# Openings of three stages waited for part by part, taps copied by ScalarE, and a last batch finished tile by tile

**Trace summary.** The page is one execution under the profiler, slowest core; times in us unless marked ns, Lnnn a source line. Parts: engine busy times, 40 slices in busy tenths (PEclk is TensorE's granted clock), DMA queues, the critical chain, the costliest instruction groups (busy, mean ns, idle before and its releaser), DMA issues. The chain is left out here.

```text
span 5111.1 us, 74776 instructions
## 1 busy us (share of the span) xinstructions
PE 4759.1 (93%) x23400; PEld 3559.3 (70%) x23400; DVE 4378.2 (86%) x7661; ACT 3613.4 (71%) x7804; POOL 2396.3 (47%) x1637
## 2 busy tenths in 40 slices
PE   7999899999999999699999699999999999999997
PEld 6888788888888888476767466556555655555654
DVE  4334399999999999599999799999999999999998
ACT  3333388888888888333434398888888988898987
POOL 1000000000000000334433288998989898989897
PEclk9999999999999999799999799999999999999999
DMA  5665543343333433334434344444444435354534
GB/s 189 214 214 190 169 98 88 96 98 85 98 97 86 100 95 88 118 111 142 133 127 130 104 132 148 133 150 149 150 147 148 152 130 167 130 167 133 165 133 136
DMA packets 471081, 682.56 MB, mean 134 GB/s; under 512 B 99873, under 2 KB 230945, under 8 KB 470690
## 3 DMA queue, kind: packets, MB, share of 16 engines
q1 hardware_dynamic: 470690, 677.79, 43.0%
HBM read 476.33 MB, written 201.33 MB: 133 GB/s over the span
## 5 line engine op out<-in xcount | busy, mean ns | idle before, releaser
L1807 PE MATMUL p_bank<-p_g_h,p_win 128*128 128x512 f32 (+1 forms) x3328 | 1418.1, 426 | 114.3 <-DVE p_total L1722 83.7
L1807 PE MATMUL p_bank<-p_g_l,p_win 128*128 128x512 f32 (+1 forms) x3328 | 1316.8, 396 | 0.0
L1537 POOL TENSOR_TENSOR p_total<-p_total,p_bent 128x512 f32<-128x512 f32 x800 | 1132.4, 1426 | 168.7 <-ACT p_bent L1610 168.7
L1807 PEld LDWEIGHTS p_bank<-p_g_h,p_win 128*128 128x128 f32 (+1 forms) x3328 | 630.9, 190 | 472.2 <-issue 277.9
L1527 POOL TENSOR_TENSOR p_g_l<-p_full,p_g_h 128x512 fp32r<-128x512 f32 (+1 forms) x416 | 713.8, 1716 | 79.4 <-ACT p_g_h L1571 72.8
L613 DVE TENSOR_REDUCE p_nmax<-p_score 128x1 f32<-128x1024 f32 x512 | 624.8, 1220 | 122.0 <-PE p_score L492 122.0
L430 POOL TENSOR_TENSOR p_res<-p_folded,p_rinv 128x256 f32<-128x256 f32 x128 | 78.7, 615 | 1387.5 <-DVE p_rinv L633 1386.6
L580 ACT ACTIVATE p_e_h<-p_turned 128x512 fp32r<-128x512 f32 x1024 | 556.7, 597 | 232.5 <-PE p_turned L504 232.2
L1807 PEld LDWEIGHTS p_bank<-p_g_l,p_win 128*128 128x128 f32 (+1 forms) x3328 | 633.6, 190 | 102.3
L620 DVE TENSOR_TENSOR p_e_l<-p_turned,p_e_h 128x512 fp32r<-128x512 f32 x1024 | 655.7, 682 | 11.1 <-ACT p_e_h L580 2.1
L570 ACT ACTIVATE p_expd<-p_score,p_nmax 128x1024 f32<-128x1024 f32 x512 | 574.4, 1122 | 10.9 <-DVE p_nmax L613 10.9
(11 more groups left out here) (190 smaller groups left out, 8135.7 us busy)
## 6 DMA issues: line engine op xcount, KB each, us to landing
p_win<-chosen SPq DMA_DIRECT2D x416, 256.0 KB, 2.8
p_win<-chosen SPq DMA_DIRECT2D x416, 192.0 KB, 3.1
p_f_win<-feat_rows SPq DMA_DIRECT2D x208, 256.0 KB, 3.7
p_f_win<-feat_rows SPq DMA_DIRECT2D x208, 192.0 KB, 4.1
p_x_tok<-in_x SPq DMA_DIRECT2D x16, 2048.0 KB, 9.4
qk_hi<-p_qk_out SPq DMA_DIRECT2D x64, 512.0 KB, 2.7
qk_lo<-p_qk_out SPq DMA_DIRECT2D x64, 512.0 KB, 3.6
v_split<-p_v_out SPq DMA_DIRECT2D x64, 512.0 KB, 3.2
```

The costliest lines, as they stand in the source:

```text
L1537: pool.tensor_tensor(row, row, bent[:, g, j - 1, :], ALU.add).then_inc(pool_added, 1)
L1807: ins = pe.matmul(bank[:, g, j, :], win[rows, v % 2, c, t * P:(t + 1) * P], gg[rows, v % 2, c, :], start=c == 0 and part == 0, stop=c == 1 ...
```

**Timings so far.**

| what | us |
|---|---|
| median of three runs (range) | 5117.13 (5116.3 to 5118.24) |
| the profiled execution: time, span | 5113.18, 5111.1 |
| busy TensorE, VectorE, ScalarE, GpSimd | 4759.1, 4378.2, 3613.4, 2396.3 |
| first product of the projections starts, its second product ends | 36.99, 44.12 |
| first product of the mixing starts | 2092.78 |
| first product of the convolution starts, first statistics | 2912.41, 2919.01 |
| last row tile written by VectorE starts | 5105.70 |

**Task.**

```
x = x + L0(_gn(x))
    qkv = x @ w_qkv                       # 8 batches of 1024 tokens, 512 channels
    out = softmax(q * SCALE @ k) @ v      # per head, over channels-first tokens
    y = out @ w_out + b_out; y = (y - mean) * rsqrt(var + eps) * gamma + beta
x = x + L1(_gn(x))
    A = norm @ diag(W) @ norm.T ; top = argmax of A in each of 32 frames
    y = conv over 7 frames of top features + conv_b      # 26 positions
    ln = layernorm(y) * ln_gamma + ln_beta
    out = mean over positions of where(ln >= 0, ln, 0.01 * ln)
```

**Change tried.** In the projections' first batch VectorE makes the low parts of the first half of x, between the low parts of the weights, and TensorE waits for each part ahead of the matmul that reads it. In the mixing the weights are loaded first and split first, on a semaphore of their own, and VectorE makes the low parts of the first batch. In the convolution the transposed taps are copied early, ScalarE copies the spread taps out of PSUM, and the reciprocal moves behind the first two windows. At the end each row tile is finished when its own sums are there.

```diff
...
             def stage(s, b, last):
-                if s == SPLIT:
+                if s == SPLIT and b > 0:
                     for k in range(KC):
                         pool.wait_ge(hi_x, b * 2 * KC + k + 1)
                         pool.tensor_tensor(x_l[:, k, half(0)], x_ch[:, k, half(0)],
...
+            def weights_low(parts):
+                for k in parts:
+                    dve.wait_ge(w_high, k + 1)
+                    dve.tensor_tensor(w_l[:, k, :], w_raw[:, k, :], w_h[:, k, :].bitcast(F32),
+                                      ALU.subtract).then_inc(w_low, 1)
...
                 if s == NORM + KC and last is None:
+
+                    weights_low(range(KC // 2))
                     for k in range(KC):
-                        dve.wait_ge(w_high, k + 1)
-                        dve.tensor_tensor(w_l[:, k, :], w_raw[:, k, :], w_h[:, k, :].bitcast(F32),
-                                          ALU.subtract).then_inc(w_low, 1)
+                        dve.wait_ge(hi_x, k + 1)
+                        dve.tensor_tensor(x_l[:, k, half(0)], x_ch[:, k, half(0)],
+                                          x_h[:, k, half(0)].bitcast(F32), ALU.subtract).then_inc(lo_first, 1)
+                    weights_low(range(KC // 2, KC))
...
-                if q == 0:
-                    pe.wait_ge(w_low, KC)
+                if q == 0 and b > 0:
                     pe.wait_ge(lo_first, b * KC + KC)
-                if q == 1:
+                if q == 1 and b > 0:
                     pe.wait_ge(lo_second, b * KC + KC)
                 pe.wait_ge(lo_done, b * TILES + q + 1)
                 for n, (w, xx) in enumerate(((w_h, x_h), (w_h, x_l), (w_l, x_h))):
                     for k in range(KC):
+                        if b == 0 and q < 2:
+
+                            if n == 0:
+                                pe.wait_ge(w_high, k + 1)
+                                pe.wait_ge(hi_x, q * KC + k + 1)
+                            if n == 1:
+                                pe.wait_ge((lo_first, lo_second)[q], k + 1)
+                            if n == 2:
+                                pe.wait_ge(w_low, k + 1)
...
+            sp.dma_start(w_raw, w_out.rearrange("(k p) c -> p k c", p=P)).then_inc(w_loaded, 16)
             load_o(0)
-            sp.dma_start(w_raw, w_out.rearrange("(k p) c -> p k c", p=P)).then_inc(c_loaded, 16)
...
-            for k in range(KC):
-                low_part(0, k)
-            pool.wait_ge(c_loaded, 16 * 5)
+
+            pool.wait_ge(c_loaded, 16 * 4)
+            pool.wait_ge(o_low, KC)
...
+            act.wait_ge(w_loaded, 16)
+            for k in range(KC):
+                act.activation(w_h[:, k, :], w_raw[:, k, :], ACT.Copy).then_inc(w_high, 1)
             for k in range(KC):
                 high_part(0, k)
-            act.wait_ge(c_loaded, 16 * 5)
-            for k in range(KC):
-                act.activation(w_h[:, k, :], w_raw[:, k, :], ACT.Copy).then_inc(w_high, 1)
+            act.wait_ge(c_loaded, 16 * 4)
...
+            for k in range(KC):
+                dve.wait_ge(o_high, k + 1)
+                dve.tensor_tensor(o_l[:, k, :], o_l[:, k, :].bitcast(F32), o_h[:, k, :].bitcast(F32),
+                                  ALU.subtract).then_inc(o_low, 1)
...
+            act.wait_ge(taps_full, 1)
+            for c in range(2):
+                act.activation(taps[:, c, :], bank[:, 0, 1 + c, :], ACT.Copy).then_inc(taps_ready, 1)
...
+            dve.wait_ge(w_turned, 1)
+            done(dve.tensor_copy(w_t[0:KS, :], bank[0:KS, 0, 0, :]))
             done(dve.tensor_reduce(b_col[96:97, 0:1], b_row[96:97, :], AX.X, ALU.add))
...
-            dve.wait_ge(w_turned, 1)
-            done(dve.tensor_copy(w_t[0:KS, :], bank[0:KS, 0, 0, :]))
-            done(dve.reciprocal(shift[:], size[:]))
-            done(dve.tensor_tensor(shift[:], shift[:], bet[:], ALU.mult))
-            dve.wait_ge(taps_full, 1)
-            done(dve.tensor_copy(taps[:], bank[:, 0, 1:3, :]))
...
+                if w == 0:
+                    dve.wait_ge(taps_ready, c + 1)
...
+            done(dve.reciprocal(shift[:], size[:]))
+            done(dve.tensor_tensor(shift[:], shift[:], bet[:], ALU.mult))
             done(dve.tensor_copy(shift_h[:], shift[:]))
...
+            before = adds_until(STEPS - 1) - 4
+
+            def finish(n, g, j):
+                t = g * BANKS + j
+                if j in BY_DVE:
+                    dve.wait_ge(dve_added, before + DVE_AT[g, j])
+                else:
+                    dve.wait_ge(pool_added, before + POOL_AT[g, j])
+                dve.tensor_tensor(total[:, 1, t, :], total[:, 1, t, :], gain[:], ALU.mult).then_inc(gained, 1)
+                dve.wait_ge(gained, NT * (B - 1) + n + 1)
+                dve.wait_ge(mid_loaded, 16 * B)
+                dve.tensor_tensor(mid[:, t, :], mid[:, t, :], total[:, 1, t, :], ALU.add).then_inc(finished, 1)
+
+            finish(0, 0, 0)
+            finish(1, 0, 3)
             for j in BY_DVE:
                 add(STEPS - 1, 1, j)
-            dve.wait_ge(pool_added, 4 * (TO - 1) * B)
-            for t in range(NT):
...
+            for n, j in enumerate(BY_POOL):
+                finish(2 + n, 0, j)
+            for n, j in enumerate((0, 3, 2, 1)):
+                finish(4 + n, 1, j)
...
-            pe.wait_ge(setup, 8)
+            pe.wait_ge(setup, 3)
...
-            pe.wait_ge(setup, 14)
+            pe.wait_ge(setup, 11)
+            pe.wait_ge(taps_ready, 2)
```

More of the change, by code:

```diff
@@ L722, in mixing_phase @@
         c_loaded = sem("c_loaded")
+        w_loaded = sem("w_loaded")
         w_high = sem("w_high")
@@ L1121, in choose @@
                                       ALU.is_equal).then_inc(hot_done, 1)
-            dve.wait_ge(c_loaded, 16 * 5)
+            dve.wait_ge(c_loaded, 16 * 4)
             for b in ROUNDS:
@@ L1424, in convolution_phase @@
         taps_full = sem("taps_full")
+        taps_ready = sem("taps_ready")
         bias_high = sem("bias_high")
@@ L1613, in _ @@
             act.wait_ge(ones_done, 4)
-            act.wait_ge(setup, 5)
+            act.wait_ge(setup, 6)
             for k in range(2):
                 act.activation(g_h[96:97, k, 1, :], b_row[96:97, :], ACT.Copy).then_inc(bias_high, 1)
+            act.wait_ge(taps_full, 1)
+            for c in range(2):
+                act.activation(taps[:, c, :], bank[:, 0, 1 + c, :], ACT.Copy).then_inc(taps_ready, 1)
             for w in range(2):
```

**Forecast.** Nothing in the repeated steps gets shorter; four once-run delays count where the waiting engine sets what follows. They sum to 14.8 us: 5117.1 - 14.8 = 5102.3, predicted 5102 us, range 5096 to 5109.

**After the run.** Change in run time: -0.3%.

The changed kernel takes 5100.91 us (median of 11 runs, 5097.28 to 5107.67) against 5117.13 us before (median of 11 runs, 5113.66 to 5120.23). The ratio is 0.997 with a 95% interval of 0.9961 to 0.998: 16.2 us less, with the interval from 10 to 20 us. The profiled pair differs by less, 5111.1 against 5100.6 us of span, since the profiled run of before, at 5113.18 us, lies 4 us under its median.

A forecast was written before the change was run, and what follows sets the result against it.

The forecast's parts named there:

- the four terms: Delays at the openings of the first, third and fourth stage and the last batch's end: 7.3, 3.4, 1.5 and 2.6 us.
- Projections, 7.3 us forecast: Opening of the first stage: product 1 ends near 36.4 instead of 44.1 us; 7.3 us taken off, kept afterwards.
- The step that held: Projections: TensorE is dense after the opening, so the 7.3 us gained there is kept.
- The fear that a TensorE with gaps would warm later: Projections' opening: TensorE with gaps may warm later, so 7.3 us was taken off, a little less than the difference.
- Mixing, 3.4 us forecast: Third stage's opening: weights loaded first, activations' low parts end near 2089.3 against TensorE's start at 2092.78, 3.4 us.
- Convolution, 1.5 us forecast: Fourth stage's opening: first tap product some 5 us earlier, but only the 1.22 us copy really leaves VectorE; 1.5 us.
- the reciprocal was only postponed: Convolution's opening: reciprocal (3.35 us) and its product move ahead of the first statistics, where VectorE is still late.
- The step that failed: Convolution: VectorE stays the late engine before the first statistics, so the gain is what leaves it, 1.5 us.
- End, 2.6 us forecast: Last batch's end: two of eight pairs of 0.69 us operations move into VectorE's idle time, 2.6 us.
- GpSimd's additions as a possible brake: Last batch's end: GpSimd's additions may slow the two pairs moved into VectorE's idle time; term 2.6 us.
- the sum of 14.8 us: Whole kernel: 14.8 us from projections, mixing, convolution and end, taken off 5117.1 to give 5102.3 us.

**Why the time was as predicted, and two of the four terms were not.**

The main cause of the gain is the opening of the projections. There the first products waited for GpSimd's four subtractions of 128 x 512 (11.0 us); VectorE does them in 2.5 us, and TensorE starts on the parts that are ready. With that part of the change alone the kernel took 5104.71 us against 5114.53, 9.8 us less by the medians (ratio 0.9978, 0.997 to 0.9987, which is 6.6 to 15 us); with all the rest but not that, 5111.44 us, 3.1 us less (0.9994, 0.9985 to 1.0003). The first stage is 594.7 to 595.9 us long in the five traces with it, and 602.8 and 604.5 us in the two without.

The whole, forecast at 5102 us, came out at 5100.91. Point by point:

- *Projections, 7.3 us forecast.* Right: the last group of the second product began 7.8 us earlier and the stage ended 7.8 us earlier. The step that held is that TensorE is dense after this opening, so what it gains there is kept. The fear that a TensorE with gaps would warm later cost nothing that can be seen: the four matmuls of that last group took 1.09 us, and 1.07 before.
- *Mixing, 3.4 us forecast.* The opening itself was right: the first product came 16.7 us after the stage began instead of 20.8, 4.1 us earlier. Missed was what the moved wait does to ScalarE. Its wait for the constants used to be consumed by the splitting of the weights; now it stands next to the wait for the first variance, so that the table load of the square root was held back with it and its 1.28 us came onto the path of the first batch. With that wait moved to a later place the load stood 31 us ahead of the root again. The Trainium skill, page "ScalarE: Activation LUTs", section "What ACT_TABLE_LOAD costs", has about 1283 ns for a load, which the trace's 1.28 us confirm; of the further drain of some 1380 ns that the section adds there is no sign here, the root starting 1.29 us after the load, and the measurement decides. What remained, 2.8 us, is there in the trace up to the store of the last batch's rows (697.2 us into the stage instead of 700.0). Then 1.4 us of it were lost in unchanged code, at a granted clock of 0.91 and 0.75 in two stretches of 10 us where the trace before has 1.00 and 0.83. That part is chance: in another run with the same mixing code, the one with the last batch finished in one loop as before, the clock was 1.00 and 0.83 there. The same code spreads by more than that: unchanged, the mixing took 816.2 us in one run and 812.1 in another, 3.7 us of it by which of VectorE and GpSimd came first in one pair of operations (2.1 us) and by sixteen matmuls (8.83 and 7.23 us, so 1.6 us).
- *Convolution, 1.5 us forecast.* Wrong: the stage is 2222.9 us long before and after. The forecast was right that the reciprocal was only postponed, and the first statistics did come 2.4 us earlier counted from the stage's start. The step that failed is that it stopped there. TensorE, started 4.6 us earlier counted from the stage's start, ran out of work, waited 3.5 us for VectorE, was granted 0.50 of its clock afterwards, and its matmuls took 0.63 instead of 0.40 us; on the third step 0.3 of the 2.4 us were left. In that other run, which has the same opening, the matmuls fell to 0.63 us only 1.6 us after the wait, and 1.8 us were left there. With the reciprocal put back ahead of the tap products the first convolution started 4.0 us later, and the stage was 1.0 us longer, less than the spread of the traces with the changed opening (2221.2 to 2223.4 us).
- *End, 2.6 us forecast.* Wrong, and it is the clearest miss: from the last reciprocal to the end it takes 20.25 us instead of 20.0, and with the last batch finished in one loop as before, the rest of the change kept, 20.1 us. The forecast named GpSimd's additions as a possible brake but charged almost nothing for it. The four early operations took 1.34 to 1.75 us each instead of 0.69, 6.4 us together, GpSimd's four additions 6.27 instead of 4.94 us, and VectorE's own last additions, which needed only 1.3 us, had to stand behind them until 5086.71. The Trainium skill, page "SBUF — State Buffer", section "SBUF: two separate sides", says that a VectorE operation with two inputs in SBUF and a GpSimd operation that reads SBUF take one shared port pair in turn, each for its whole length. The trace agrees as to which operations are slowed: the early pairs read two SBUF tiles, while the additions that read PSUM, beside the same GpSimd additions in the kernel before, took 1.28 us for two. As to the length it shows less: strictly in turn, the eight operations would need 4.94 + 4 x 0.69 = 7.7 us, and they took 6.8 (5079.97 to 5086.78).

So the sum of 14.8 us was near the measured 16.2 with two of its terms worth nothing, and that it came so near is in part luck. The trace pair, stage by stage, accounts for 10.5 us: 7.8 projections, 1.3 attention (unchanged code, chance), 1.4 mixing, nothing in the convolution. The rest lies between the profiled runs and the medians: the profiled run before took 5113.18 us where the median is 5117.13, the one after 5102.35 where it is 5100.91. An interval of 10 to 20 us holds both numbers. What stays open is how much of the difference between the 9.8 us of the projections alone and the 16.2 us of the whole is real: the trace has 2.8 us for the mixing's opening, but the mixing was not timed alone, and the two intervals, 6.6 to 15 us and 10 to 20, overlap.

**What to carry to other kernels.**

Look first for the stage whose busiest engine is dense after the opening: time won there is kept, as the 7.8 us of the projections were. Where the engine that starts early only runs into another that is late, the start is worth what the late engine is relieved of, and an idle TensorE may pay for the gap with its clock. Work moved into an engine's idle time is free only if it doesn't use what the engine being waited for is using: VectorE operations on two SBUF tiles beside GpSimd additions slowed both here. And when a wait is moved, look at what it now stands next to; two waits ahead of a function with another table can hold the table load back too.

**What the runs showed of the hardware that was not expected.**

- One pair of operations in unchanged code went either way: VectorE 2.83 us and GpSimd 2.39 us in one run, VectorE 0.74 us and GpSimd 7.64 us in another. In the second case the batch was 2.1 us faster there, as VectorE was on the path.
- Attention's code was the same in all seven kernels, and its stage took 1467.5 to 1469.3 us. In the kernel before, the last of the opening's matmuls to take 0.63 us began 17 us after the stage did (619.73 us), in the changed kernel 12 us (606.78). Over these matmuls the changed kernel's lead grew from 7.5 us (first matmul at 603.66 against 611.13) to 9.1 (a later one at 610.09 against 619.16), and it is 9.1 at the end of attention: the 1.3 us by which its stage is shorter come from there. They are chance: with the same projections and attention, and only the mixing's wait moved, the stage took 1469.1 us.
- The changed kernel's runs spread over 10.4 us (5097.28 to 5107.67), those of the kernel before beside them over 6.6 us; edits worth 1 to 3 us in such a kernel are read from the traces, not from a few timed runs.
